# Attention scores from two float32r parts with even and odd heads in two row halves

**Profile.** How to read it: one execution, slowest core, us unless ns; L and a number is a source line. 1 busy time by engine, 2 the same in 40 slices (tenths; PEclk the granted TensorE clock), 3 DMA queues, 4 the chain that set the end, 5 groups by cost and what they waited for, 6 DMA issues and landing times.

```text
span 680.5 us, 10621 instructions
## 1 busy us (share of the span) xinstructions
PE 588.8 (87%) x4002; PEld 253.8 (37%) x4002; DVE 496.7 (73%) x1009; ACT 373.5 (55%) x520; POOL 129.2 (19%) x127
## 2 busy tenths in 40 slices
PE   2745646888889999999959999999599999999996
PEld 1534422344444434443414344434143434333332
DVE  6979459899967787788728777887287778888240
ACT  1545320111246667667626676676366766766896
POOL 6657222771000000000000000000000000047730
PEclk9969667899999999999969999999699999999999
DMA  5959959910000000001950000019500000011231
GB/s 126 169 172 154 184 180 173 171 52 14 11 7 17 17 15 13 19 15 35 116 69 17 15 13 17 17 33 121 67 17 14 13 17 17 15 33 42 56 95 32
DMA packets 49221, 40.40 MB, mean 59 GB/s; under 512 B 6579, under 2 KB 41907, under 8 KB 49171
## 3 DMA queue, kind: packets, MB, share of 16 engines
q1 hardware_dynamic: 47123, 35.50, 29.5%
q0 software_dynamic: 2048, 4.23, 2.4%
HBM read 23.35 MB, written 16.07 MB: 58 GB/s over the span
## 4 chain that ended last, share of the span: by engine, by line
PE 65%; DVE 14%; DMA 10%; ACT 4%; issue 3%; SPq 2%; POOL 1%; ACTq 0%; DVEq 0%
PE PS L940 18%; PE PS L786 16%; PE PS L925 14%; DVE MXP L625 6%; DMA U<-slot_x 6%; PE PS L895 5%; DMA split_scr<-U 4%; PE PS L890 3%; PE PS L858 3%; ACT U L521 2%; PE PS L900 2%; PE PS L910 1%; DVE U L706 1%; DVE U L705 1%; SPq L285 1%
## 5 line engine op out<-in xcount | busy, mean ns | idle before, releaser
L625 DVE TENSOR_REDUCE MXP<-PS 128x1 f32<-128x512 f32 x512 | 336.7, 688 | 113.9 <-PE PS L786 113.3
L521 ACT ACTIVATE U<-PS 128x1024 f32<-128x1024 f32 x256 | 252.3, 1022 | 91.4 <-PE PS L925 85.8
L786 PE MATMUL PS<-KS,QS 96*128 96x512 bf16 x512 | 197.8, 394 | 26.5 <-DVE MXP L625 20.1
L940 PE MATMUL PS<-U 128*32 128x256 f32 x2048 | 160.3, 392 | 0.4 <-ACT U L521 0.4
L925 PE MATMUL PS<-QS,KS 99*128 99x512 bf16 x512 | 152.1, 381 | 1.5 <-ACT U L521 0.9
L786 PEld LDWEIGHTS PS<-KS,QS 96*128 96x128 bf16 x512 | 49.9, 98 | 144.4 <-DVE MXP L625 91.6
L419 POOL COPY U<-VALL 128x544 f32 (+1 forms) x8 | 5.3, 668 | 433.6 <-PE PS L940 433.5
L940 PEld LDWEIGHTS PS<-U 128*32 128x32 f32 x2048 | 42.4, 108 | 79.7 <-issue 73.9
L925 PEld LDWEIGHTS PS<-QS,KS 99*128 99x128 bf16 x512 | 47.9, 99 | 62.2 <-issue 15.5
L895 PE MATMUL PS<-WGU,U 128*128 x82 | 43.7, 615 | 0.0
L502 ACT ACTIVATE U<-PS 128x256 f32<-128x256 f32 x41 | 15.7, 384 | 48.7 <-PE PS L900 48.7
(11 more groups left out here) (110 smaller groups left out, 511.1 us busy)
## 6 DMA issues: line engine op xcount, KB each, us to landing
split_scr<-U SPq DMA_DIRECT2D x16, 384.0 KB, 5.5
QS<-split_scr SPq DMA_DIRECT2D x24, 256.0 KB, 13.1
KS<-split_scr SPq DMA_DIRECT2D x24, 256.0 KB, 14.9
slot_x<-ZER SPq DMA_DIRECT2D x1, 2795.0 KB, 22.1
U<-slot_x SPq DMA_DIRECT2D x43, 65.0 KB, 1.8
slot_y<-U SPq DMA_DIRECT2D x41, 64.0 KB, 1.5
RES<-in_x_dram SPq DMA_DIRECT2D x8, 256.0 KB, 3.1
out_dram<-RES SPq DMA_DIRECT2D x3, 512.0 KB, 5.1
```

What stands on the lines that cost most here:

```text
L521: nc.scalar.activation(PR[:, (v % 2) * 2 + hp], PS[:, 2 * hp:2 * hp + 2, :], ACT.Exp, scale=SCALE).then_inc(p_done, 1)
L625: nc.vector.tensor_reduce(MXP[:, slot, row, j % 2:j % 2 + 1], PS[:, 4 + j % 2, :], AX.X, ALU.max).then_inc(a_max, 1)
L786: mm(PS[:, 4 + kh, :], QS[0:KR, par, head, qt * P:(qt + 1) * P], KS[0:KR, par, head, kh * CH:(kh + 1) * CH], start=True, stop=True).then_i ...
L940: last = mm(PS[j * VM:(j + 1) * VM, 6, q], VST[:, g, kt, j, :], PR[:, (u % 2) * 2 + j // 2, j % 2, q], start=(kt == 0 and part == 0), stop ...
```

**Timings so far.**

| what | value |
|---|---|
| median time of 3 runs | 685.14 us (684.89 to 688.34) |
| profiled execution: span | 680.5 us |
| TensorE (PE) busy | 588.8 us, 87% |
| VectorE (DVE) busy | 496.7 us, 73% |
| ScalarE (ACT) busy | 373.5 us, 55% |
| chain that ended last | PE 65%, DVE 14%, DMA 10%, ACT 4% |
| chain by line | L940 values 18%, L786 row-maximum products 16%, L925 scores 14% |

**Task.**

```python
xn = layernorm(x)
q, k, v = (lowrank(xn, U, V, b) for U, V, b in ...)      # per head: (xn V^T) U^T + b
scores = einsum('bqhd,bkhd->bhqk', q, k) / sqrt(16)
attn = softmax(scores) @ v
xf = layernorm(xn) * ln_w + ln_b
top = argmax(xf @ router_w); s = sigmoid(max(xf @ router_w))
routed = expert_top(s * xf)                              # silu(gate) * up, then down
shared = silu(xf @ sh_gate) * (xf @ sh_up) @ sh_down
out = x + attn + xn + routed + shared
```

**Change tried.** q and k are now split into two float32 parts, where the high part keeps 12 bits: ScalarE writes q and 4096 q, VectorE makes (4097 q) - (4096 q), GpSimd subtracts this from q. There are three products of parts in place of six. Three slots of 16 rows and the three rows for the maximum are 51 rows, and even heads stand on partitions 0 to 50, odd heads on 64 to 114. The products read them as float32r. The row-maximum products go through a pair of heads in turn, even and odd, and the two score products are ordered so that the halves alternate. The rows for the maximum are float32, and six transfers load them in place of three.

```diff
-    Q_PART = (0, 0, 0, 1, 1, 2)
-    K_PART = (0, 1, 2, 0, 1, 0)
-    NPART, NSLOT = 3, len(Q_PART)
+    Q_PART = (0, 0, 1)
+    K_PART = (0, 1, 0)
+    QPART, NPART, NSLOT = 2, 3, len(Q_PART)
+    SPLIT = 4096.0
+    HALF = P // 2
...
-    split_scr = nc.dram_tensor("split_scr", [2, NPART, D, B * S], BF16, kind="Internal").ap()
+    split_scr = nc.dram_tensor("split_scr", [2, QPART, D, B * S], F32, kind="Internal").ap()
...
-        QS = sb("QS", [P, 2, H, S], BF16)
-        KS = sb("KS", [P, 2, H, S], BF16)
+        QS = sb("QS", [P, 2, H // 2, S])
+        KS = sb("KS", [P, 2, H // 2, S])
...
-                        src = split_scr[k, which[slot], :, b * S:(b + 1) * S].rearrange("(h d) t -> d h t", h=H)
-                        sp.dma_start(T[rows, par, :, :], src).then_inc(stack_in, 16)
+                        src = split_scr[k, which[slot], :, b * S:(b + 1) * S].rearrange("(h e d) t -> e d h t", h=H // 2, e=2)
+                        for e in range(2):
+                            rows = slice(e * HALF + slot * DH, e * HALF + (slot + 1) * DH)
+                            sp.dma_start(T[rows, par, :, :], src[e]).then_inc(stack_in, 16)
...
-                        for a in range(NPART):
-                            sp.dma_start(QS[KR + a:KR + a + 1, par, g * HG:(g + 1) * HG, :],
-                                         NMT[a * HG:(a + 1) * HG, :]).then_inc(nm_in, 16)
+                        for e in range(2):
+                            for a in range(NPART):
+                                row, r0 = e * HALF + KR + a, (a * 2 + e) * (HG // 2)
+                                sp.dma_start(QS[row:row + 1, par, g * (HG // 2):(g + 1) * (HG // 2), :],
+                                             NMT[r0:r0 + HG // 2, :]).then_inc(nm_in, 16)
...
-                    nc.gpsimd.tensor_tensor(PARTS[:, s, :, 2, :], QF[:, s], PARTS[:, s, :, 1, :],
+                    nc.gpsimd.tensor_tensor(PARTS[:, s, :, 1, :], PARTS[:, s, :, 1, :], PARTS[:, s, :, 0, :],
                                             ALU.subtract).then_inc(parts_done, 1)
...
-                    act.wait_ge(rest_done, n - 1)
-                    nc.scalar.activation(PARTS[:, s, :, 1, :], QF[:, s], ACT.Copy).then_inc(part1_done, 1)
...
-                        nc.scalar.activation(QF[:, z, k, :], PS[:, 2 + k, :], ACT.Identity, bias=BQK[:, k:k + 1])
-                        last = nc.scalar.activation(PARTS[:, z, k, 0, :], PS[:, 2 + k, :], ACT.Identity, bias=BQK[:, k:k + 1])
+                        nc.scalar.activation(PARTS[:, z, k, 1, :], PS[:, 2 + k, :], ACT.Identity, bias=BQK[:, k:k + 1])
+                        last = nc.scalar.activation(PARTS[:, z, k, 0, :], PS[:, 2 + k, :], ACT.Identity,
+                                                    bias=BQK[:, 2 + k:3 + k], scale=SPLIT)
...
-                    nc.vector.tensor_tensor(QF[:, q % 2], QF[:, q % 2], PARTS[:, q % 2, :, 0, :], ALU.subtract).then_inc(rest_done, 1)
+                    high = PARTS[:, q % 2, :, 0, :]
+                    nc.vector.scalar_tensor_tensor(high, PARTS[:, q % 2, :, 1, :], SPLIT + 1.0, high, ALU.mult,
+                                                   ALU.subtract).then_inc(high_done, 1)
...
-                row_max(first, ahead % 2, j // 2, j)
+                hp, qt, kh, e = j // (4 * TB), j // 4 % TB, j // 2 % 2, j % 2
+                row_max(first, ahead % 2, (2 * hp + e) * TB + qt, kh, j)
...
-                qt, kh = j // 2 % TB, j % 2
+                qt, kh, e = j // 4 % TB, j // 2 % 2, j % 2
+                rows = slice(e * HALF, e * HALF + KR)
...
-                mm(PS[:, 4 + kh, :], QS[0:KR, par, head, qt * P:(qt + 1) * P],
-                   KS[0:KR, par, head, kh * CH:(kh + 1) * CH], start=True, stop=True).then_inc(a_ps, 1)
+                mm(PS[:, 4 + e, :], QS[rows, par, pair, qt * P:(qt + 1) * P].bitcast(F32R),
+                   KS[rows, par, pair, kh * CH:(kh + 1) * CH].bitcast(F32R), start=True, stop=True).then_inc(a_ps, 1)
...
-                for j in range(2):
-                    head = g * HG + 2 * hp + j
-                    last = mm(PS[:, 2 * hp + j, :], KS[0:KM, b % 2, head, kt * P:(kt + 1) * P],
-                              QS[0:KM, b % 2, head, qh * CH:(qh + 1) * CH], start=True, stop=True)
+                pair = g * (HG // 2) + hp
+                for e in (1 - hp, hp):
+                    rows = slice(e * HALF, e * HALF + KM)
+                    last = mm(PS[:, 2 * hp + e, :], KS[rows, b % 2, pair, kt * P:(kt + 1) * P].bitcast(F32R),
+                              QS[rows, b % 2, pair, qh * CH:(qh + 1) * CH].bitcast(F32R), start=True, stop=True)
```

More of the change, by code:

```diff
@@ L21, in build_kernel @@
                  gate_w, up_w, down_w, sh_gate, sh_up, sh_down, out):
-    F32, BF16 = mybir.dt.float32, mybir.dt.bfloat16
+    F32, F32R, BF16 = mybir.dt.float32, mybir.dt.float32r, mybir.dt.bfloat16
     I32, U32 = mybir.dt.int32, mybir.dt.uint32
@@ L109, in build_kernel @@
         XFT = sb("XFT", [P, B * S])
-        U1 = sb("U1", [P, 7168])
+        U1 = sb("U1", [P, 7680])
         XN = U1[:, 0:1024].rearrange("p (s t d) -> p s t d", s=2, t=TC)
         XNT = U1[:, 1024:2048].rearrange("p (s n) -> p s n", s=2)
-        QF = U1[:, 2048:4096].rearrange("p (s k n) -> p s k n", s=2, k=2)
-        PARTS = U1[:, 4096:7168].bitcast(BF16).rearrange("p (s k a n) -> p s k a n", s=2, k=2, a=NPART)
+        PARTS = U1[:, 2048:6144].rearrange("p (s k a n) -> p s k a n", s=2, k=2, a=QPART)
         TH = U1[:, 0:1024].rearrange("p (c n) -> p c n", c=IC)
         HID = U1[:, 1024:3072].rearrange("p (s c n) -> p s c n", s=2, c=IC)
[L118 to L122, removed]
+        PREF = U1[:, 6144:6400].rearrange("p (t e) -> p t e", t=NT)
+        T128 = U1[:, 6400:6656].rearrange("p (e t) -> p e t", e=E)
+        TOT = U1[:, 6656:6912].rearrange("p (e t) -> p e t", e=E)
+        INC = U1[:, 6912:7168].rearrange("p (e t) -> p e t", e=E)
+        TIDX = U1[:, 7168:7168 + NS * E].rearrange("p (t e) -> p t e", t=NS)
         PR = U1[:, 0:4096].rearrange("p (s j n) -> p s j n", s=4, j=2)
@@ L144, in build_kernel @@
         WQKV = sb("WQKV", [P, 3, D])
-        BQK = sb("BQK", [P, 2])
+        BQK = sb("BQK", [P, 4])
         LNC = sb("LNC", [P, 2])
@@ L151, in build_kernel @@
         ONE = sb("ONE", [P, P])
-        ONEB = sb("ONEB", [NPART, P], BF16)
+        ONEB = sb("ONEB", [NPART, P])
         ST = sb("ST", [P, 4, TC, 6])
@@ L174, in build_kernel @@
         NMP = sb("NMP", [P, 2, TB, NPART, HG], BF16)
-        NMT = U1[0:NPART * HG, 6656:7168].bitcast(BF16)
+        NMT = U1[0:NPART * HG, 6656:7680]
         REC = sb("REC", [P, TC, HG])
@@ L190, in build_kernel @@
         zT_ps, xfT_ev, lg_ps = (sem(n) for n in ("zT_ps", "xfT_ev", "lg_ps"))
-        rest_done, part1_done, parts_done = sem("rest_done"), sem("part1_done"), sem("parts_done")
+        high_done, parts_done = sem("high_done"), sem("parts_done")
         parts_out = [sem(f"parts_out{s}") for s in range(2)]
@@ L210, in build_kernel @@
         N_W2, N_W3 = 3, 2 + IC
-        N_STACK = 2 * NSLOT
+        N_STACK = 2 * 2 * NSLOT
+        N_NM = 2 * NPART
         SHARES = 3
@@ L265, in _ @@
                          ZER[:, 0:ROW].unsqueeze(1).to_broadcast([P, NS + 2, ROW])).then_inc(zero_out, 16)
-            sp.dma_start(KS[KR:KM, :, :, :].rearrange("p a h t -> p (a h t)").rearrange("p (n m) -> p n m", m=P),
-                         ONEB[:, :].unsqueeze(1).to_broadcast([NPART, 2 * H * S // P, P])).then_inc(ones_in, 16)
+            for e in range(2):
+                sp.dma_start(KS[e * HALF + KR:e * HALF + KM, :, :, :].rearrange("p a h t -> p (a h t)").rearrange("p (n m) -> p n m", m=P),
+                             ONEB[:, :].unsqueeze(1).to_broadcast([NPART, H * S // P, P])).then_inc(ones_in, 16)
             def load_stack(b, part, parts=1):
@@ L273, in load_stack @@
                 for slot in range(part * NSLOT // parts, (part + 1) * NSLOT // parts):
-                    rows = slice(slot * DH, (slot + 1) * DH)
                     for k, (T, which) in enumerate(((QS, Q_PART), (KS, K_PART))):
-                        src = split_scr[k, which[slot], :, b * S:(b + 1) * S].rearrange("(h d) t -> d h t", h=H)
-                        sp.dma_start(T[rows, par, :, :], src).then_inc(stack_in, 16)
+                        src = split_scr[k, which[slot], :, b * S:(b + 1) * S].rearrange("(h e d) t -> e d h t", h=H // 2, e=2)
+                        for e in range(2):
+                            rows = slice(e * HALF + slot * DH, e * HALF + (slot + 1) * DH)
+                            sp.dma_start(T[rows, par, :, :], src[e]).then_inc(stack_in, 16)
             for c in range(NCH):
@@ L393, in _ @@
                     s = n % 2
-                    pool.wait_ge(part1_done, n - 1)
-                    nc.gpsimd.tensor_tensor(PARTS[:, s, :, 2, :], QF[:, s], PARTS[:, s, :, 1, :],
+                    pool.wait_ge(high_done, n - 1)
```

(39 more changed lines are left out.)

**Forecast.** The prediction took TensorE to bound the kernel, with VectorE next. Pairing was to save 0.5 us a unit in 108 of 128 units, 54 us less, with setup stores at nothing: 631 us, range 598 to 690.

**Effect.** Run time went up by 18.4%.

The changed kernel takes 819.18 us in the median of 4 runs, against 685.01 us for the kernel before on the same chip: a ratio of 1.1844, with a 95% interval of 1.1787 to 1.1902. The ratio rests on the two quicker runs, 804.97 and 816.46 us, as the others (821.91 and 969.33 us) had a still lower clock. It is slower by 18%.

What follows compares the result with a forecast made beforehand.

Steps and rivals of the forecast that it cites:

- The larger stores of the setup: In the setup, 512 KB stored per tensor and chunk where it stored 384, one ScalarE copy fewer; counted as nothing.
- TensorE bounds the kernel, at a granted clock of 0.97.: Main loop, 306 to 459 us: TensorE busy 144.4 of 153 us, 3.93 us in each unit of 4.16.
- the sentence on the other side: Strongest way to a slower kernel: float32r operands at half the bf16 rate, 731 us; chance of slower 0.18.
- Six paired products take three slots, 0.64 us less.: First two gaps of a unit: six products alternate between row halves, at best 0.64 us less; 0.5 us taken.
- VectorE at 3.09 us a unit becomes the next limit.: Main loop: pairing leaves TensorE 3.29 us a unit, just above VectorE's 3.09, so VectorE limits next.
- Float32 weight loads may no longer hide.: Paired products: loads of 190 ns against 97 for bf16 may be exposed; one reason for 0.5 us, not 0.64.
- If float32r streams at half the bf16 rate, 731 us.: Main loop: five paired slots of 0.43 us replace eight of 0.21, 0.43 us more a unit; chance of slower 0.18.

**Why the prediction was wrong.**

The forecast was 631 us, 54 us faster than before; the change made the kernel 134 us slower. The main cause is TensorE's granted clock: in the changed kernel it stood near 1.2 GHz in four stretches of the loop of 286 us together. These hold 169 row maxima, which at the 1.03 us each of its full-clock stretches would have taken 174 us. The stretches so cost 112 us: 9 us are waits for transfers, and some 103 us the low clock. The kernel before loses about 20 us around its two waits for transfers (46 us for 27 row maxima, where its own 0.98 us each make 26), and 15 of them are the waits themselves (7.6 and 7.4 us). Net this is 92 of the 134 us: some 98 us more from the clock, 6 us less from shorter waits. With only the loads of q and k moved, one execution escaped the long half-clock stretches and took 706.88 us at a mean clock of 0.939, 22 us over the kernel before; three others took 794 to 805 us at 0.79 to 0.80. The rest of the 134 us is the full-clock unit (four row-maximum products, four scores and two rounds of values), 0.21 us longer in 108 units (23 us), 15 us more before the first score (207.2 against 192.3 us), and 4 us that this split leaves over. The larger stores of the setup, which the forecast put at nothing, are at most a small part of the 15 us: with the same stores and bf16 reads the first score came at 194.3 us.

Point by point:

- "TensorE bounds the kernel, at a granted clock of 0.97." The first half was right. The failing step was to carry the clock over into a kernel whose products are different. The sum had no term for it, and neither had the sentence on the other side. Both kernels fall to the lower level after TensorE has waited for a transfer, 7.6 us in the one before and 4.8 us in the changed one. The one before was back some 5 us after TensorE was at work again, the changed one after 158. The Trainium skill, in "TensorE: Matmul & The Clock Gate", section "HAM oscillation — how this bites in real kernels", describes such a fall after waits for transfers between bursts; the trace agrees as far as the fall goes (1.00 to 0.50), while a low clock that lasts through 158 us of TensorE shown busy is not what that section describes. Two more falls of the changed kernel, at 211 and 272 us, follow no such wait, and what brings the clock back is not shown: the same products ran at the full clock for 90 us from 290 us on.
- Which part of the change does it? Neither alone. With bf16 reads in the same half rows the kernel took 695.71 us at a clock of 0.92, with float32r over all rows 718.32 us at 0.945. Only float32r in half rows gave 819 us, at 0.79 in the profiled run. What the chip weighs in these products isn't shown, nor whether it is the half rows or the pairing, so that this part of the cause stays open.
- "Six paired products take three slots, 0.64 us less." The forecast took 0.5 of it, off a unit of 4.16 us. The pairing itself is real: two scores add 0.24 us where they added 0.43. The Trainium skill states in "TensorE: Matmul & The Clock Gate", section "The mechanism" of the part on packing, that products in different row groups overlap, and the trace agrees. But the unit at full clock was 4.12 us, where the forecast comes to 3.66. Its 4.16 us took in a wait of 7.6 us for a transfer; at the full clock the unit before was 3.91. The chain of the changed kernel at full clock shows where it went (L936 the scores, L796 the row-maximum products, L951 the values):

```profile
670.64 0.50 PE PS L796
671.14 0.24 PE PS L936
671.38 0.35 PE PS L796
671.73 0.24 PE PS L936 x2
671.97 0.45 PE PS L796
672.41 0.57 PE PS L951 x8
```

  A row-maximum product now adds 0.35 to 0.50 us where it added 0.22 between two scores. With float32r operands over all rows, where nothing can be paired, the unit is 4.17 us: the pairing was worth 0.05 us, a tenth of the 0.5 taken.
- "VectorE at 3.09 us a unit becomes the next limit." It limited sooner than its mean share says. A row-maximum product waits until the one two before it is reduced, which sets 0.65 us for each gap. In the kernel before, a gap with two scores was 0.22 + 0.43 = 0.65 us already, so shortening the scores there left a wait in place of the gain. In gaps with expert tiles VectorE idles, and what it loses there it cannot make up (this is argued, not measured). With the maximum taken over half of the columns, the kernel with bf16 reads in half rows went from 695.71 to 653.42 us, a gain of 42, and the kernel before from 684.87 to 674.78, a gain of 10.
- "Float32 weight loads may no longer hide." This was a right doubt, taken too small. The loads of the row-maximum products went from 97 to 183 ns at full clock. The same halves with bf16, loads of 94 ns, have a unit of 3.92 us against 4.12: 0.20 us, about 22 us over 108 units. Two paired scores add 0.23 us in bf16 and 0.24 in float32r, so that the loads are the likely reason; no run changes them alone.
- "If float32r streams at half the bf16 rate, 731 us." It doesn't: two of 512 columns over all rows add 0.47 us, against 0.43 in bf16. The range failed on a cause that the prediction had not listed.

**What to carry to other kernels.**

Ask of a change to TensorE's products what it does to the granted clock, and look at the clock row before any other; here float32r products in half of the rows lost the clock that the estimate was made with. A gain is worth something only in the gaps where that engine is last: compare gap by gap with the engine that frees its buffers, not by mean busy shares. Operands with longer weight loads cost most here where a product starts after a wait, with nothing ahead of it to hide the load: 0.43 us for a float32r row-maximum product over all rows, against 0.24 behind two scores.

**What the runs showed of the hardware.**

- The lower clock can last: in the changed kernel at 0.50 from about 390 to 540 us, while TensorE is shown as busy throughout. Here is a piece of that stretch of the chain:

```profile
423.86 0.72 PE PS L796
424.58 0.43 PE PS L936 x2
425.01 2.00 PE PS L905 x2
```

  Two scores together still take one slot, now 0.43 us, and a row-maximum product 0.72 us, which is that 0.43 and the 0.29 us of its weight load, so that the load seems to have nothing to hide behind.
- Executions of one program differ by 20%, and the time goes with the clock: 804.97 us at 0.801 and 969.33 us at 0.606 for the changed kernel.
- How long the clock stayed low after a wait for a transfer differed with the products that followed: 4 to 6 us in the kernel before and with float32r over all rows, 6 and 20 us with bf16 in half rows, 158 and 61 us with float32r in half rows. These products alone don't fix it: with the loads of q and k spread, one fall of the float32r half rows, at 395 us, lasted only 4 us.
- Float32r products of 512 columns run at about the bf16 rate (0.23 to 0.24 us each at the full clock, against 0.22), but their weights load in 183 ns where bf16 takes 94 to 97.
